# A selective scan with a feed-forward layer: TensorE's order of work in a slot, the last placement of a chunk, and the issuing engines of the head are changed

**Trace summary.** The page is one execution under the profiler, slowest core; times in us unless marked ns, Lnnn a source line. Parts: engine busy times, 40 slices in busy tenths (PEclk is TensorE's granted clock), DMA queues, the critical chain, the costliest instruction groups (busy, mean ns, idle before and its releaser), DMA issues.

```text
span 771.3 us, 16970 instructions; the slowest of 8 cores (767.5 to 771.3 us)
## 1 busy us (share of the span) xinstructions
PE 656.5 (85%) x6560; PEld 345.9 (45%) x6560; DVE 694.9 (90%) x599; ACT 654.9 (85%) x990; POOL 557.3 (72%) x306
## 2 busy tenths in 40 slices
PE   2255998899898989989899989989898989899895
PEld 2222544444454535445454544445454544444473
DVE  6449999999999999999899999999999998989981
ACT  3259798899989999899999999998999989798933
POOL 7619959797988979798788979798697959602100
PEclk9999999999999999999999999999999999999996
DMA  3332222222222221222222121222221122120000
GB/s 85 81 88 75 54 63 62 60 65 57 80 53 71 66 59 64 63 72 52 78 53 70 58 68 64 59 82 48 72 63 58 59 61 66 46 72 34 24 16 14
DMA packets 72146, 46.95 MB, mean 61 GB/s; under 512 B 56057, under 2 KB 62650, under 8 KB 71994
## 3 DMA queue, kind: packets, MB, share of 16 engines
q1 hardware_dynamic: 72066, 45.87, 21.6%
HBM read 34.11 MB, written 11.73 MB: 59 GB/s over the span
## 4 chain that ended last, share of the span: by engine, by line
PE 34%; ACT 21%; DVE 15%; issue 14%; SPq 6%; DMA 6%; POOL 3%; ACTq 0%; DVEq 0%
PE y_ps L638 13%; DVE state L965 13%; ACT decay L780 8%; PE input_ps L599 7%; PE exponent_ps L580 7%; ACT hidden L895 5%; DMA delta_rows<-delta_parts 3%; SPq L447 3%; ACT state L767 2%; SPq L479 2%; PE post_ps L719 1%; ACT c_cols L831 1%; ACT xn_t L854 1%; PE post_ps L743 1%; DMA dx_parts<-dx_parts_sb 1%
## 5 line engine op out<-in xcount | busy, mean ns | idle before, releaser
L965 DVE TENSOR_TENSOR_SCAN state<-decay,state 128x1040 f32<-128x1040 f32 x256 | 611.8, 2412 | 21.3 <-ACT decay L780 13.0
L767 ACT ACTIVATE state<-input_ps 128x1024 f32<-128x1024 f32 x248 | 276.8, 1116 | 48.1 <-PE input_ps L599 44.6
L638 PE MATMUL y_ps<-state,c_cols 128*32 128x128 f32 x3968 | 280.8, 411 | 18.5 <-DVE y_tok L981 10.2
L780 ACT ACTIVATE decay<-exponent_ps 128x1024 f32<-128x1024 f32 x252 | 262.1, 1040 | 6.8 <-PE exponent_ps L580 6.1
L580 PE MATMUL exponent_ps<-delta_rows,a_rows 128*128 128x256 bf16 x1008 | 154.1, 276 | 45.7 <-ACT decay L780 35.0
L638 PEld LDWEIGHTS y_ps<-state,c_cols 128*32 128x32 f32 x3968 | 124.8, 119 | 103.1 <-issue 71.9
L599 PE MATMUL input_ps<-dx_rows,b_rows 128*128 128x512 bf16 x504 | 155.4, 391 | 1.9 <-ACT state L767 1.9
L1123 POOL COPY state<-state 128x64 f32<-128x64 f32 x56 | 96.0, 1714 | 75.1 <-DVE state L965 75.1
L580 PEld LDWEIGHTS exponent_ps<-delta_rows,a_rows 128*128 128x128 bf16 x1008 | 88.4, 98 | 116.7 <-ACT decay L780 87.2
L599 PEld LDWEIGHTS input_ps<-dx_rows,b_rows 128*128 128x128 bf16 x504 | 29.2, 98 | 111.2 <-issue 83.9
L341 POOL TENSOR_SCALAR x_ln<-x,moments,rstd 128x256 f32<-128x256 f32 x14 | 69.7, 4975 | 1.5
(11 more groups left out here) (128 smaller groups left out, 567.2 us busy)
## 6 DMA issues: line engine op xcount, KB each, us to landing
b_rows<-b_parts SPq DMA_DIRECT2D x128, 72.0 KB
dx_rows<-dx_parts SPq DMA_DIRECT2D x128, 72.0 KB
delta_rows<-delta_parts SPq DMA_DIRECT2D x256, 36.0 KB
b_parts<-b_parts_sb SPq DMA_DIRECT2D x64, 48.0 KB, 1.9
dx_parts<-dx_parts_sb SPq DMA_DIRECT2D x64, 48.0 KB, 2.0
delta_parts<-delta_parts_sb SPq DMA_DIRECT2D x32, 96.0 KB, 2.2
x_in<-in_x SPq DMA_DIRECT2D x16, 128.0 KB, 2.2
x_res<-in_x SPq DMA_DIRECT2D x16, 128.0 KB, 2.2
```

Of the source, the lines that this page charges most:

```text
L638: last = mm(y_ps[32 * g:32 * g + 32, 0:P], c_cols[:, kp, t, :], state[:, kp, :, 1 + G * (2 * s + n) + g], start=(s == 0 and n == 0), stop= ...
L767: act.activation(state[:, (k + 1) % 2, :, 1 + 2 * G * s:1 + 2 * G * (s + 1)], filled[:, :].rearrange("p (t d) -> p d t", t=2 * G), ACT.Copy)\
L780: act.activation(decay[:, s % 4, :, 1:W], exponent_of(st, k, s)[:, :].rearrange("p (d t) -> p d t", t=TC), ACT.Exp).then_inc(decay_made.ha ...
L965: dve.tensor_tensor_scan(stretch, decay[:, s % 4, :, :].rearrange("p d t -> p (d t)"), stretch, 0.0, ALU.mult, ALU.add).then_inc(scanned.h ...
```

**Timings so far.**

- time, median of 3 runs: 772.71 us (772.52 to 772.96)
- profiled execution: time: 773.09 us
- profiled execution: span of the slowest core: 771.3 us
- spans of the eight cores: 767.5 to 771.3 us
- VectorE busy: 694.9 us (90%)
- TensorE busy: 656.5 us (85%)
- ScalarE busy: 654.9 us (85%)
- GpSimd busy: 557.3 us (72%)
- VectorE / ScalarE / TensorE busy between 400 and 600 us: 192.97 / 186.03 / 181.82 us
- VectorE / ScalarE / TensorE busy between 0 and 40 us: 21.29 / 11.82 / 9.87 us
- start of the first and of the last scan: 55.5 and 745.8 us

**Reference program.**

```python
def step(h, inp):                       # over the 512 tokens of a sequence
    dt, bt, xt, ct = inp
    dA = jnp.exp(dt[..., None] * A)     # 256 channels x 64 states
    h = dA * h + (dt * xt)[..., None] * bt[:, None, :]
    y = jnp.einsum('bdn,bn->bd', h, ct)
    return (h, y)
xn = layernorm(x) * ln_w + ln_b         # on x that is itself a layernorm of the input
dtr, B_ssm, C_ssm = split(xn @ w_xproj)
delta = softplus(dtr @ w_dt + b_dt)
x = x + (scan(step) + x * Dp) @ w_out
s = layernorm(x) @ Win + bin_
g = sum_h(relu(s * W1 + b1) * W2) + b2  # 64 groups of 16
out = x + g @ Wout + bout
```

**Change tried.** In each slot but a chunk's second, TensorE sums y before it makes the exponents. The last placement of a chunk is made in two halves of the channels, the second with a semaphore of its own (`rest_placed`). In the head, ScalarE's queue issues `per_row`, the late weights (`out_proj`, `bout`), the first write of dx and the first load of dx; the order of SyncE's issues is another; the inputs of the very first chunk are all made in slot 15 of step -1; TensorE waits for two weights in place of four. In a step, the next tile's delta rows are loaded ahead of the store of the output, and their second half ahead of the write of b.

```diff
-    WEIGHT_LOADS = 4
+    WEIGHT_LOADS = 2
+    LOAD_FIRST_DX = 4
-    FIRST_INPUTS = (4, 4, 5, 6, 8, 9, 11, 12)
+    FIRST_INPUTS = (15,15,15,15,15,15,15,15)
...
 # SyncE, first_steps
                 write_b(Step(-2))
-                load_a()
                 next_x(Step(-2))
                 load_b(Step(-1), 0)
-                write_dx(Step(-2))
                 write_delta(Step(-2))
+                write_b(Step(-1))
+                sp.wait_ge(*Step(-1).of(delta_written, 1))
                 sp.wait_ge(rows_zeroed.handle, 2)
-                load_dx(Step(-1), 0)
-                sp.wait_ge(*Step(-1).of(delta_written, 1))
                 load_delta(Step(0), 0, 0)
-                write_b(Step(-1))
+                load_a()
                 load_b(Step(-1), 1)
...
 # TensorE
             def exponent(st, k, s):
                 if last_chunk(st, k) and s == 1:
-                    pe.wait_ge(*st.of(input_placed, 0, UNITS))
+                    pe.wait_ge(*st.of(rest_placed, 0, 1))
...
             def scan_input(st, k, s):
                     pe.wait_ge(*st.of(input_placed, 0, 8 * k + s))
+                    if s == 0:
+                        pe.wait_ge(*st.of(rest_placed, 0, k))
...
             def step(st):
+                if r == 1:
+                    pe.wait_ge(late_weights.handle, 16 * WEIGHT_LOADS)
...
-                        if is_chunk(2 * r + k):
+                        before, kb, sb = slot_before(st, k, s)
+                        y_first = s != 1
+                        if is_chunk(2 * r + k) and not y_first:
                             exponent(st, k, s)
-                        before, kb, sb = slot_before(st, k, s)
                         if is_chunk(2 * before.r + kb - 1) and before.r < TILES:
                             y_sum(before, kb, sb)
+                        if is_chunk(2 * r + k) and y_first:
+                            exponent(st, k, s)
...
 # ScalarE
+            act.dma_start(per_row_sb[:, :], per_row).then_inc(per_row_loaded.handle, 16)
...
+            act.wait_ge(weights_loaded.handle, 16 * WEIGHT_LOADS)
+            act.dma_start(out_proj_sb[:, :], out_proj).then_inc(late_weights.handle, 16)
+            act.dma_start(bout_sb[:, :], bout.to_broadcast([P, D])).then_inc(late_weights.handle, 16)
...
-                act.activation(state[:, (k + 1) % 2, :, 1 + 2 * G * s:1 + 2 * G * (s + 1)],
-                               filled[:, :].rearrange("p (t d) -> p d t", t=2 * G),
-                               ACT.Copy)\
-                   .then_inc(first_placed[0].handle if first_chunk(st, k) else input_placed.handle, 1)
+                placed = first_placed[0] if first_chunk(st, k) else input_placed
+                parts = 2 if s == UNITS - 1 else 1
+                for part in range(parts):
+                    ch = slice(part * (P // parts), (part + 1) * (P // parts))
+                    act.activation(state[:, (k + 1) % 2, ch, 1 + 2 * G * s:1 + 2 * G * (s + 1)],
+                                   filled[:, :].rearrange("p (t d) -> p d t", t=2 * G)[:, ch, :],
+                                   ACT.Copy).then_inc((rest_placed if part else placed).handle, 1)
...
             def prepare(st, slot):
+                if first_of_all(st) and slot == PROJECT - 1:
+                    write_dx(act, st)
+                if st.r == -1 and slot == LOAD_FIRST_DX:
+                    act.wait_ge(rows_zeroed.handle, 1)
+                    load_dx(act, st, 0)
...
 # VectorE, ahead of the scan of slot s
+                            if s == UNITS // 2:
+                                dve.wait_ge(*st.of(rest_placed, 0, k))
```

More of the change, by code:

```diff
@@ L194, in build @@
          setup_dve, setup_act, setup_done, a_split, a_written, a_loaded, ffn_setup, ffn_biased, diag_made,
-         ffn_ready) = (
+         ffn_ready, late_weights) = (
             sig(name, 0) for name in (
@@ L198, in build @@
                 "c_zeroed", "setup_dve", "setup_act", "setup_done", "a_split", "a_written", "a_loaded", "ffn_setup",
-                "ffn_biased", "diag_made", "ffn_ready"))
+                "ffn_biased", "diag_made", "ffn_ready", "late_weights"))
         exponent_filled = sig("exponent_filled", 16)
@@ L205, in build @@
         input_placed = sig("input_placed", 16)
+        rest_placed = sig("rest_placed", 2)
         first_placed = [sig(f"first_placed{p}", 0) for p in range(2)]
@@ L409, in both_blocks, with load_dx, write_dx @@
             return b_parts[:, a, :, :].rearrange("p h (b c) -> p (h b) c", c=NS)[:, 0:2 * H2:3, :]
+        def load_dx(queue, st, k):
+            if not is_chunk(2 * st.r + 2 + k):
+                return
+            queue.wait_ge(*st.of(dx_written, 1))
+            queue.wait_ge(*st.of(input_filled, 0, 8 * k + 8))
+            for g in range(G):
+                lo = (2 * g + k) * QT * P
+                queue.dma_start(dx_rows[32 * g:32 * g + TERMS, k, g, :, :].rearrange("p q c -> p (q c)"),
+                             all_parts_thrice(dx_dram[st.r + 1, :, lo:lo + QT * P])
+                             ).then_inc(rows_loaded[k].handle, 16)
+        def write_dx(queue, st):
+            queue.wait_ge(*st.of(dx_last, 2))
+            for g in range(G):
+                queue.dma_start(token_group(dx_dram[st.r + 2], g),
+                             dx_parts[g:P:G, :, :, :].rearrange("p h a c -> p (h a) c")
+                             ).then_inc(dx_written.handle, 16)
         Step.setup = setup_done
@@ L417, in _ @@
             sp.dma_start(x_in[:, :], x[0:P, :]).then_inc(x_loaded.handle, 16)
[L418 to L422, removed]
+            sp.dma_start(x_proj_sb[:, :], x_proj).then_inc(weights_loaded.handle, 16)
+            sp.dma_start(wdt_sb[:, :], dt_proj).then_inc(weights_loaded.handle, 16)
             def write_a():
@@ L461, in load_b @@
                                  ).then_inc(rows_loaded[k].handle, 16)
[L463 to L473, removed]
             def write_b(st):
@@ L489, in write_delta @@
                     ).then_inc(delta_written.handle, 16)
[L491 to L496, removed]
             def load_x(tile):
@@ L510, in first_steps @@
                 write_b(Step(-2))
-                load_a()
                 next_x(Step(-2))
                 load_b(Step(-1), 0)
-                write_dx(Step(-2))
                 write_delta(Step(-2))
+                write_b(Step(-1))
+                sp.wait_ge(*Step(-1).of(delta_written, 1))
                 sp.wait_ge(rows_zeroed.handle, 2)
-                load_dx(Step(-1), 0)
-                sp.wait_ge(*Step(-1).of(delta_written, 1))
                 load_delta(Step(0), 0, 0)
-                write_b(Step(-1))
+                load_a()
                 load_b(Step(-1), 1)
-                load_dx(Step(-1), 1)
+                load_dx(sp, Step(-1), 1)
                 load_delta(Step(0), 0, 1)
                 next_x(Step(-1))
-                write_dx(Step(-1))
+                write_dx(sp, Step(-1))
                 write_delta(Step(-1))
@@ L534, in step @@
                 load_b(st, 0)
-                load_dx(st, 0)
+                load_dx(sp, st, 0)
                 load_delta(st, 1, 1)
@@ L541, in step @@
                 load_b(st, 1)
-                load_dx(st, 1)
+                load_dx(sp, st, 1)
+                sp.wait_ge(*st.of(delta_written, 1))
+                load_delta(Step(r + 1), 0, 0)
                 if is_tile(r - 2):
@@ L546, in step @@
                     sp.dma_start(out[(r - 2) * P:(r - 1) * P, :], y_out[:, :]).then_inc(out_stored.handle, 16)
-                sp.wait_ge(*st.of(delta_written, 1))
-                load_delta(Step(r + 1), 0, 0)
                 if is_tile(r + 2):
-                    write_dx(st)
+                    write_dx(sp, st)
                     write_delta(st)
+                load_delta(Step(r + 1), 0, 1)
                 if is_tile(r + LEAD):
                     write_b(Step(r + 1))
-                load_delta(Step(r + 1), 0, 1)
             first_steps()
@@ L566, in _ @@
             pe.wait_ge(setup_done.handle, 1)
-            pe.wait_ge(weights_loaded.handle, 16 * WEIGHT_LOADS)
             def exponent(st, k, s):
@@ L684, in prepare @@
                 if slot == PROJECT and is_tile(r + LEAD):
+                    if r == -LEAD:
+                        pe.wait_ge(weights_loaded.handle, 16 * WEIGHT_LOADS)
                     pe.wait_ge(*st.of(x_scaled, LEAD, H2))
@@ L971, in step @@
                         run_finish(finish, st, UNITS * k + s)
-                if r == -1:
+                if r == -2:
                     ffn_constants()
@@ L1180, in step @@
                 carry(st, 0, 1)
+                if r == LAG:
+                    pool.wait_ge(late_weights.handle, 16 * WEIGHT_LOADS)
                 if is_tile(r - 2):
```

**Forecast.** VectorE was taken to set the pace from the first scan on, with 256 scans of 2.41 us, 612 us. The sum was 772.7 - 5 (slot order) - 4 (head) = 763.7 us, predicted as 764 us, range 757 to 771 us.

**Outcome.** Change in run time: -1.4%.

The changed kernel takes 761.62 us (median of 4 runs, 761.5 to 763.37) against 772.62 us before: 0.9864 of the time, 95% interval 0.9847 to 0.9881, or 11 us less.

What follows compares the result with a forecast made beforehand.

Steps and rivals of the forecast that it cites:

- With y first: In each slot, TensorE sums y until the decay is done, inputs follow the exponents at once; 5 us of the scan's waiting saved.
- The halved placement: At a chunk's first slot, the scan starts about half of 1.1 us earlier, for one more ScalarE instruction per chunk; counted as nothing.
- The strongest way to the other side: In the slots, late decays make each of 256 scans wait 0.1 us more: up to 794 us; slower by over 0.2%: 0.13.
- a third of the slots: Milder case of late decays: only a third of the slots are hit, about 778 us.
- The head: 4 us.: Before the first scan at 55.5 us, earlier dx issues and the third tile's earlier preparation together save 4 us.
- ScalarE issues the dx write and load without queueing: In the head, ScalarE issues dx's write and load without queueing behind other transfers, about 3 us earlier.
- The preparation moves under the wait for dx, 1 to 3 us: In the head, the third tile's preparation goes ahead of the inputs, while dx is awaited, taking 1 to 3 us more off.

**Why the time was forecast and its reasons were not.**

The time came out at 761.6 us, 2.4 us from the 764 us that were forecast and inside the range of 757 to 771 us. The direction and the size hold. Of the reasons, one holds in part and one does not, and the main cause was left out: that the number came so near is luck.

**The main cause is an order of issues on SyncE, the engine whose queue starts most transfers.** In the kernel before, the second half of a tile's delta rows was loaded behind the write of b, which waits for the last part of b. The rows are wanted in the tile's fifth slot, and TensorE waited for them 13 times, 10.3 us in all between 60 and 730 us. With SyncE's order within a step changed and nothing else, the kernel took 762.45 us against 771.28, a ratio of 0.9889; with the head changed too, 759.75 against 771.37. With the write of b alone put back ahead of that load in this last one, the kernel took 767.27 us, a ratio of 0.9947 in place of 0.9850, and the wait was 10.3 us again. VectorE's idle time before the first two scans of the tiles' second chunks went with it: 13.4 us per core before, 5.5 us with SyncE's order alone, 13.2 us with the write of b put back. The prediction did not mention this order, and so put it at nothing. The trace of the kernel before had the wait in its second row of TensorE's waits, and the change moves exactly that load.

**"With y first, TensorE fills the time until the decay is done; of the scan's 12.3 us of waiting I take a third to a half, 5 us."** This step failed. TensorE does fill its time, and ScalarE waits far less for inputs (14.0 us in place of 48.1), but it waits for exponents in their place: 37.6 us before the decays after the change. The scan waits for decays, and its wait from 60 to 730 us was 12.3 us before and 13.5 us after. With y behind the exponents again, all else as changed, the kernel took 760.57 us, ratio 0.9841 to before against 0.9864: y ahead gives nothing and may cost some 2 us. The step read an idle time (ScalarE in front of the inputs) as if filling it would reach VectorE. But inputs are wanted a chunk later, and decays in the same slot: of ScalarE's two waits only the one ahead of the decays stands near the scan, and with y first that one grew from 6.8 to 37.6 us.

**"The halved placement: I put it at nothing."** Right without y ahead, wrong beside it. Without y ahead of the exponents, the halves change nothing (0.9841 with them, 0.9850 without, both with the new head and SyncE's new order). With y ahead they decide: the kernel with y ahead and the placement whole took 774.03 us, ratio 1.0023. There the decays come late and a chunk's first scan waits for the whole placement: 11.6 us of idle time per core stood before the chunks' first scans, and 10.4 us before their third, against 2.8 and 1.8 us with the halves. The two parts that the change names first come to nothing or a small loss together.

**The strongest way to the other side** was "exponents behind y make the decays late, and the scan waits". It happened: y ahead costs 13 us (1.0023 against 0.9850) where the placement is whole. It was given as a way for all slots alike, and the traces show it at the chunks' starts; the halves, put at nothing, are what kept it from the result. (For a third of the slots its own terms give 777 us, not 778.)

**"The head: 4 us."** Its mechanism holds in part, and its size nearly. The first scan starts 7.4 us earlier, not 4, but with the head alone the kernel took 767.51 us against 772.69, 5.2 us less, and 2.9 us were lost again between the first and the last scan (692.6 against 689.8 us). On top of SyncE's order the head gives 0.0039 of the time, 3.0 us (0.9850 with both, 0.9889 with SyncE's order alone). The reason "ScalarE issues the dx write and load without queueing" is not it: with both issues in SyncE's queue again, in the new order, the first scan started at 47.8 us and the kernel took 762.07 us. This agrees with the Trainium skill, "DMA: Bandwidth & Descriptors", section "Issuing engines are not separate DMA queues": transfers started by several engines run on the same 16 DMA engines, and a second issuer saves only the time to issue, here 2.6 to 3.4 us of four issues that SyncE had free at that moment. What is left is the new order of the head's issues. Two things no longer stand ahead of dx: the two late weights, without which TensorE starts at 7.6 and not 9.5 us, and the load of a, 3.1 us of issuing. They were not run apart, so their shares stay open. The write of dx went out 4.3 us and its load 7.1 us earlier, not 3. "The preparation moves under the wait for dx, 1 to 3 us" is not shown: the first inputs moved to slot 15 in the kernel before gave 772.35 us against 772.69, with the first scan where it was. Its worth in the new head was not tried.

So two errors met: 5 us were booked for an order that gave none, and the 9 us of an order of issues were not booked. Measured, the terms are 8.8 us for SyncE's order, 3.0 us for the head on top of it, and 1 us lost by y ahead and the halves together (0.9864 against 0.9850, within the noise).

**What to carry to other kernels.**

Read a diff for every queue that it touches, and look first at the waits that end on a DMA: a load stuck behind an issue that waits for something else comes late though its transfer is not slow, and moving it cost nothing here and gave 9 us. Before booking an engine's idle time as a gain, ask when its product is wanted: ScalarE's 45 us in front of inputs wanted a chunk later were worth nothing, TensorE's 10 us in front of rows wanted at once were worth 9. And of two parts that come in together, undo each by itself and then both: here one part's worth of 12 us was only the repair of the other's damage.

**What the runs showed of the hardware.**

A scan is not 2.41 us long by itself. In the kernel before, over eight cores, the scans with no two-input operation of GpSimd beside them took 2.32 us on average and those beside one for over 2 us of their length 2.45 us; after the change 2.32 and 2.51 us. The mean scan grew from 2412 to 2441 ns on the cores shown, 8 us over 256 scans, so part of the idle time taken from VectorE went back into longer scans. That is no matter of how densely the scans stand: the mean over eight cores was 2413 to 2417 ns in the four kernels whose delta rows came late, and 2430 to 2442 ns in the six with SyncE's new order, also in the one at 774.03 us, where VectorE stood idle most. What makes them longer stays open. The GpSimd side suffers far more: its operations on two inputs of 128x256 take 0.67 us in the head and some 2.6 us beside the scans. These two rows are of the kernel before, the timeline of the head and the lines from 400 to 600 us:

```profile
49.45 0.67 POOL L371 TENSOR_TENSOR sp_t<-sp_t,delta_parts_sb 128x256 f32<-128x256 f32 x1 [13.82 <-ACT delta_parts_sb L841]
```

```profile
L359 POOL TENSOR_TENSOR sp_c<-sp_ln,sp_c 128x256 f32<-128x256 f32 x5 | 13.2, 2641 | 0.4
```

The Trainium skill, "SBUF — State Buffer", section "SBUF: two separate sides", says that a VectorE instruction with two SBUF inputs and a GpSimd instruction that reads SBUF contend for a shared pair of ports, held for a whole instruction by whichever starts first. The trace agrees: the GpSimd operations of three such lines (336 over eight cores, in the kernel before) ended 0.52 us behind the end of a scan, 97 in 100 of them within 0.02 us of that, so they seem to do their work when a scan is over. No run here separates the port from other causes.
